# Causal attention of the first half placed ahead of the last local attention, and its followers ahead of the second half's

## The diff under test

The first half's causal attention now ends before the last window step's scores, with its output projection, the norm after it and the maps of the next attention moved up as well. The second half's global attention and causal attention lie between the later steps of the first half, and the second half's causal scores and weighting are spread over the first half's expert steps. The exponential of the causal scores moves from the last convolution's evictions into the evictions of window step 6 (counted from 0). Each window's inverse deviation (`window_rstd`) is taken ahead of the convolution's evictions instead of after the first, except in step 5. `mqa_scores` and ScalarE's `mqa_weigh` are divided in two. The rotation yields between its parts, and the second half's causal work is no longer cut.

```diff
-CUT_SCORES, CUT_WEIGH = (11, 13), (8, 12)
+CUT_SCORES, CUT_WEIGH = (11, 13), (8,)
-        NORMS = [("lnga", 0), ("ln0", 0), ("lnga", 1), ("ln0", 1), ("ln1", 0), ("rms1", 0), ("rms2", 0),
+        NORMS = [("lnga", 0), ("ln0", 0), ("ln1", 0), ("rms1", 0), ("lnga", 1), ("rms2", 0), ("ln0", 1),
...
             def att0_channels(s):
                 to_channels("att0", s, qkv(s, 256), groups, Y4, [("att0_done", s + 1)],
-                            [("win_done", ITERS), ("moe_used", 4 * s)])
+                            [("moe_used", 4) if s else ("stat_used", ITERS)])
...
# TensorE
             window_kv(7)
+            att0_channels(0)
+            att0_wo(0)
+            ln1_stats(0)
             local_output(1)
             patch_output(1)
+            mqa_maps(0)
             lnga_stats(1)
+            mqa_scores(0)
             global_kv(1)
-            att0_channels(0)
-            class_output(1)
-            ln0_stats(1)
-            att0_wo(0)
-            ln1_stats(0)
-            att0_qkv(1)
-            mqa_scores(0)
-            att0_gate(1)
             mqa_weigh(0)
             att1_mo(0)
+            class_output(1)
             rms2_stats(0)
+            ln0_stats(1)
             router(0)
+            att0_qkv(1)
+            att0_gate(1)
             first_expert(0)
...
# ScalarE
-            def conv_evac(i, beside=None, rstd_at=0, exp_at=2):
+            def conv_evac(i, beside=None, exp_at=2, rstd_at=-1):
+                if i > 0 and rstd_at < 0:
+                    window_rstd(i - 1)
...
-            kv_evac(6)
-            conv_evac(7, {0: lambda: att_exp("att0", 0, 4, 16 ** -0.5)}, exp_at=3)
+            kv_evac(6, {3: lambda: att_exp("att0", 0, 4, 16 ** -0.5)})
+            conv_evac(7, exp_at=3)
...
-            experts(0, 0, 8, lambda: att_exp("att0", 1, 4, 16 ** -0.5))
-            experts(0, 1)
+            experts(0, 0)
+            experts(0, 1, 1, lambda: att_exp("att0", 1, 4, 16 ** -0.5))
...
# VectorE
             softmax_shift("att0", 4)
+            softmax_scale("att0", 0, 4)
+            run(att_w, CUT_WEIGH[0])
             window_scores(6)
-            softmax_scale("att0", 0, 4)
             window_output(6)
-            run(att_w, CUT_WEIGH[0])
-            window_scores(7)
-            run(att_w, CUT_WEIGH[1] - CUT_WEIGH[0])
-            window_output(7)
-            local_out(1)
-            norm_dve("lnga", 1, yT, xT, LC, EPS_LN, drained=[("proj_ready", 8)])
             run(att_w)
             done("att0", 0)
+            window_scores(7)
+            att0_gated(0)
+            add_to_h("wo", 0, Y4)
+            window_output(7)
+            ln1(0)
+            local_out(1)
+            rms1(0)
+            norm_dve("lnga", 1, yT, xT, LC, EPS_LN, drained=[("proj_ready", 8)])
+            mqa_softmax(0)
             global_attention(1)
-            att0_gated(0)
+            att1_add(0)
             class_token(1)
+            rms2(0)
             norm_dve("ln0", 1, hT, xT, CH, EPS_LN, drained=[("gkv_ready", 16)])
-            add_to_h("wo", 0, Y4)
-            ln1(0)
-            rms1(0)
+            router(0)
             att, att_w = att0_scores(1), att0_weigh(1)
-            run(att, 2)
-            mqa_softmax(0)
-            run(att, CUT_SCORES[0])
-            att1_add(0)
-            rms2(0)
-            router(0)
...
+            def beside_scores(n):
+                run(att, (1, 1, 1, 1, 1, 1, 4, 2, 2)[n] if n < 9 else 1)
+
+            def beside_weigh(n):
+                if n == 0:
                     run(att)
                     softmax_shift("att0", 4)
-                elif n == 10:
+                elif n == 1:
+                    centre_v()
+                elif n == 2:
                     softmax_scale("att0", 1, 4)
-                elif n > 10:
-                    run(att_w, 1)
-
-            experts(0, 0, between)
-            experts(0, 1, lambda n: run(att_w, 1) if n else centre_v())
+                else:
+                    run(att_w, 3 if n == 3 else 1)
+
+            experts(0, 0, beside_scores)
+            experts(0, 1, beside_weigh)
```

More of the change, by code:

```diff
@@ L570, in ln1_stats, with mqa_maps @@
                 norm_stats("ln1", s, hT, CH, lambda c: [("wo_used", 4 * s + 2 * c + 2)], [("wo_used", 4 * s + 4)])
-            def mqa_scores(s):
-                t_ = mqa_of[s]
+            def mqa_maps(s):
                 linear("mq", s, w_mq, yT, CH, Y4, lambda c: [norm("rms1", s, "out", c + 1)],
@@ L590, in mqa_scores @@
                 last.then_inc(sem("mv_ready"), 1)
+            def mqa_scores(s):
+                t_ = mqa_of[s]
                 pe.wait_ge(sem("mk_used"), 2 * s + 2)
@@ L878, in _ @@
             retention_qk(0, range(2, 5))
+            mqa_maps(1)
             mqa_scores(1)
@@ L1108, in mqa_exp, with mqa_transposed @@
                 A(t_.p3[:, :, 0:T], t_.p3[:, :, 0:T], ACT.Exp, scale=QC ** -0.5).then_inc(sem("att1_exp"), 1)
-            def mqa_weigh(s):
+            def mqa_transposed(s):
                 t_ = mqa_of[s]
@@ L1116, in mqa_weigh @@
                       ACT.Copy).then_inc(sem("mpT_used"), 1)
+            def mqa_weigh(s):
                 for b in range(4):
@@ L1222, in _ @@
             global_kv(0)
-            conv_evac(5, {0: lambda: ga_exp(0), 2: lambda: class_output(0), 3: lambda: ln0(0)}, 1, 4)
+            conv_evac(5, {0: lambda: ga_exp(0), 2: lambda: class_output(0), 3: lambda: ln0(0)}, 4, 1)
             att0_qkv(0)
@@ L1228, in _ @@
             conv_evac(6, exp_at=3)
-            kv_evac(6)
-            conv_evac(7, {0: lambda: att_exp("att0", 0, 4, 16 ** -0.5)}, exp_at=3)
+            kv_evac(6, {3: lambda: att_exp("att0", 0, 4, 16 ** -0.5)})
+            conv_evac(7, exp_at=3)
             kv_evac(7)
             window_rstd(7)
+            att0_channels(0)
             window_exp(7)
+            norm_squares("ln1", 0, hT, CH, lambda c: [("wo_used", 2 * c + 2)])
+            norm_means("ln1", 0, CH)
             local_output(1)
+            norm_rstd("ln1", 0, CH)
+            norm_rstd("rms1", 0, CH)
             patch_output(1)
             lnga_squares(1)
+            mqa_maps(0)
             norm_means("lnga", 1, LC)
@@ L1239, in _ @@
             lnga_affine(1)
+            mqa_exp(0)
             global_kv(1)
-            att0_channels(0)
+            mqa_transposed(0)
             ga_exp(1)
+            mqa_weigh(0)
             class_output(1)
+            att1_output(0)
             ln0(1)
-            att0_output(0)
+            router(0)
             att0_qkv(1)
-            mqa_scores(0)
-            ln_exp_table()
-            mqa_exp(0)
             att0_gate(1)
-            ln_exp_table()
-            mqa_weigh(0)
-            att1_output(0)
-            router(0)
             combine(0)
-            experts(0, 0, 8, lambda: att_exp("att0", 1, 4, 16 ** -0.5))
-            experts(0, 1)
+            experts(0, 0)
+            experts(0, 1, 1, lambda: att_exp("att0", 1, 4, 16 ** -0.5))
             ln_exp_table()
@@ L1261, in _ @@
             att0_output(1)
-            mqa_scores(1)
+            mqa_maps(1)
             retention_v(0)
             mqa_exp(1)
+            mqa_transposed(1)
             mqa_weigh(1)
@@ L1384, in window_products @@
                 dve.wait_ge(sem("rstd10"), i + 1)
-                link(V.scalar_tensor_tensor(out=q_win, in0=st[:, 0:C], scalar=st10[:, NJ:NJ + 1],
-                                            in1=bias_row[:, 2 * C:3 * C], op0=ALU.mult, op1=ALU.add))
+                V.scalar_tensor_tensor(out=q_win, in0=st[:, 0:C], scalar=st10[:, NJ:NJ + 1],
+                                       in1=bias_row[:, 2 * C:3 * C], op0=ALU.mult,
+                                       op1=ALU.add).then_inc(sem("stat_used"), 1)
+                dve.wait_ge(sem("stat_used"), i + 1)
                 prod3 = prodW.rearrange("p (j n) -> p j n", j=NJ)
@@ L1558, in rotate @@
                                      sn[:, :, h_:d].unsqueeze(2).to_broadcast(half), ALU.mult))
+                yield
                 link(V.tensor_tensor(xv, xv, cs.unsqueeze(2).to_broadcast([P, T, nh, d]), ALU.mult))
                 link(V.tensor_tensor(xv, xv, pv, ALU.add))
+                yield
             def weighted(product, reduce, cuts):
@@ L1626, in att0_scores @@
                 link(V.tensor_tensor(q[:, :, 128:192], q[:, :, 128:192], q[:, :, 192:256], ALU.mult))
-                rotate(q[:, :, 0:64], 4, 16, rope[:, 0], rope[:, 1])
                 yield
-                rotate(q[:, :, 64:128], 4, 16, rope[:, 0], rope[:, 1])
-                yield
-                yield from scores(q[:, :, 0:64], q[:, :, 64:128], 4, CAUSAL, cuts=CUT_SCORES)
+                yield from rotate(q[:, :, 0:64], 4, 16, rope[:, 0], rope[:, 1])
+                yield from rotate(q[:, :, 64:128], 4, 16, rope[:, 0], rope[:, 1])
+                yield from scores(q[:, :, 0:64], q[:, :, 64:128], 4, CAUSAL, cuts=CUT_SCORES if s == 0 else ())
             def att0_weigh(s):
                 q = qkv(s, 256)
```

(4 more changed lines are left out.)

## The program it belongs to

```python
h = tok(x)                               # local and global attention: 17 tokens per image
h = h + attn0(layernorm(h))              # causal attention, rotary, gated output, W_o
X = layernorm(h)
X1 = X + mqa(rmsnorm(X, g1))             # four query heads, one key and value head
h = h + X1 + moe(rmsnorm(X1, g2))        # router, 8 experts (top 2 weigh), one shared expert
h = h + retention(layernorm(h))
h = h + ternary_mlp(layernorm(h))
```

## Where the time went without the edit

| | |
|---|---|
| Time, median of 3 runs | 1004.6 us (1001.89 to 1005.36) |
| Profiled execution, its own time | 1004.17 us |
| Profiled execution, span | 1002.4 us |
| TensorE matmul busy | 882.7 us (88%) |
| VectorE busy | 509.1 us (51%) |
| ScalarE busy | 267.6 us (27%) |
| GpSimd busy | 84.8 us (8%) |
| Mean granted TensorE clock | 0.937 of full speed |

### Profiler output for the unedited kernel

One profiled execution on the slowest core, in us unless ns is written; L12 is line 12 of the kernel. 1 busy time (PEld: TensorE's weight loads), 2 busy tenths in 40 slices (PEclk: granted clock), 3 DMA queues, 4 the chain that ended last, 5 costly groups with the idle time before them and its releaser, 6 DMA issues. The chain is left out here.

```text
span 1002.4 us, 13533 instructions
## 1 busy us (share of the span) xinstructions
PE 882.7 (88%) x5740; PEld 657.3 (66%) x5740; DVE 509.1 (51%) x851; ACT 267.6 (27%) x575; POOL 84.8 (8%) x84
## 2 busy tenths in 40 slices
PE   6999999999999983558877999998877999999978
PEld 3768768686585763456555777765664777767756
DVE  2151551615578796495575677747153222366130
ACT  1222322243432221133532211132233111124331
POOL 0304304300402240000000000000000000000000
PEclk9999999999999997687977999998878999999999
DMA  9421321301102000521000000000000002000000
GB/s 313 138 73 37 109 68 41 109 1 41 71 1 72 1 1 0 231 110 53 23 2 1 1 0 1 1 1 1 2 2 0 1 1 79 6 1 1 12 12 22
DMA packets 11877, 41.04 MB, mean 41 GB/s; under 512 B 1776, under 2 KB 4828, under 8 KB 11432
## 3 DMA queue, kind: packets, MB, share of 16 engines
q1 hardware_dynamic: 11816, 40.17, 11.4%
HBM read 39.05 MB, written 1.11 MB: 40 GB/s over the span
## 5 line engine op out<-in xcount | busy, mean ns | idle before, releaser
L657 PE MATMUL ps<-yT,arena 128*128 128x272 f32 x576 | 151.4, 408 | 3.0 <-DVE arena L1856 1.5
L396 PE MATMUL ps<-arena 128*128 128x384 f32 x384 | 138.0, 504 | 9.2 <-DMA arena<-x_rest_dram 9.2
L414 PE MATMUL ps<-arena 128*128 128x257 f32 x576 | 130.5, 387 | 7.0 <-ACT arena L961 5.5
L657 PEld LDWEIGHTS ps<-yT,arena 128*128 128x128 f32 x576 | 109.6, 195 | 36.2 <-issue 12.9
L414 PEld LDWEIGHTS ps<-arena 128*128 128x128 f32 x576 | 111.0, 193 | 26.4 <-ACT arena L961 6.3
L396 PEld LDWEIGHTS ps<-arena 128*128 128x128 f32 x384 | 75.1, 196 | 60.6 <-issue 14.8
L1855 DVE TENSOR_TENSOR arena<-arena,ps 128x272 f32<-128x272 f32 x64 | 27.8, 435 | 105.4 <-ACT arena L1147 102.6
L1147 ACT ACTIVATE arena<-ps 128x272 f32<-128x272 f32 x72 | 28.3, 397 | 187.9 <-PE ps L657 187.8
L696 PE MATMUL ps<-arena 128*128 128x272 f32 x288 | 77.0, 394 | 0.0
L961 ACT ACTIVATE arena<-ps 128x514 f32<-128x514 f32 x72 | 42.9, 598 | 87.3 <-PE ps L414 78.0
L696 PEld LDWEIGHTS ps<-arena 128*128 128x128 f32 x288 | 55.4, 192 | 11.7
(11 more groups left out here) (286 smaller groups left out, 1243.5 us busy)
## 6 DMA issues: line engine op xcount, KB each, us to landing
arena<-x_main_dram SPq DMA_DIRECT2D x24, 768.0 KB
arena<-experts_dram SPq DMA_DIRECT2D x9, 768.0 KB, 11.8
arena<-x_rest_dram SPq DMA_DIRECT2D x24, 114.0 KB
arena<-w_dram SPq DMA_DIRECT2D x2, 1024.0 KB, 6.5
out_dram<-hT SPq DMA_DIRECT2D x4, 272.0 KB, 2.5
wattn<-attn_qkvg_dram SPq DMA_DIRECT2D x1, 1024.0 KB, 10.3
wtok<-l_qkv_dram SPq DMA_DIRECT2D x1, 768.0 KB
arena<-w_conv_dram SPq DMA_DIRECT2D x1, 512.0 KB
```

Source lines behind the costliest of these rows:

```text
L396: mm(ps[:, g % 2, 0:CONV_N], w_conv[:, kk, m * P:(m + 1) * P], x_main[r][:, kk, :], start=(kk == 0), stop=False)
L414: last = mm(ps[:, b + s, 0:KVN], patch_emb[:, kk, j * P:(j + 1) * P], w_kvc[:, kk, s, 0:KVN], start=(kk == 0), stop=(kk == 1))
L657: last = mm(ps[:, 2 + 2 * (n % 2) + w, 0:CH], w_exp[:, n // 2, w, k, (n % 2) * P:(n % 2 + 1) * P], yT[:, k, cols(s, c)], start=(k == 0), s ...
```

## Measured

The kernel now needs 2.5% less time.

The changed kernel takes 978.45 us (median, 976.29 to 979.22); the kernel before took 1003.35 us in the same comparison. The ratio is 0.9747, with a 95% interval from 0.9721 to 0.9773: 24.9 us less. The profiled execution took 979.22 us, with a span of 977.4 us. One execution of a later experiment, the changed kernel without its deferral, took 1532.98 us at a mean granted TensorE clock of 0.553, while its other five took 993.30 to 996.17 us, and ratios leave such an execution out.

A forecast was written before the change was run, and what follows sets the result against it. The prediction took a chain passing between VectorE and TensorE to bound the kernel, not either engine's total work. Minus 21, minus 6, plus 6, plus 4 gave minus 17 us, so 987 us, between 974 and 999.

The forecast's parts named there:

- the 21 us of the second half's causal work: Second half's rotation and eleven scores, ahead of the add to the first half's router, move into expert steps: minus 21 us.
- The wait before the last local attention: TensorE's 24.8 us wait, partly filled by earlier projection, norm and maps; with earlier inverse deviations credited 6 us, an estimate.
- the blocked evictions: Causal exponential inside the seventh window's evictions, input complete only at 340.0: TensorE stops some 10 us, about 6 us net.
- The expert steps, charged with 4 us: Second set of expert steps: VectorE carries all 17 weightings, 34.5 us, the longest at the end; about 4 us more.
- the way to the other side: Evictions delay the last window 10 us; VectorE limits 36 expert steps at 3.9 us, another 23 us: near 1011; slower 0.09.

## Review

### Why the forecast came out on the right side and which step of it failed

The forecast was 987 us, 17 us less than before, in a range of 974 to 999; the kernel took 978.45, which is 24.9 us less.

**The main cause.** The gain is made by three parts together, and none of the three pairs comes near it. The parts are the new window steps (causal attention of the first half ended ahead of the last local attention, inverse deviations ahead of the evictions), the new order (second half's maps and gate behind the first half's router) and the deferral (the second half's causal start, 21 us of VectorE, moved beside the expert steps). With all three the kernel is 24.9 us faster. With the deferral alone it took 1003.99 us, against 1002.21 before. With the new window steps alone it took 999.20, and with these and the deferral 999.65. With the new order and the deferral, but the old window steps, it took 1001.69, against 1001.62 before. With the new window steps and the new order, but without the deferral, it took 994.35. Put in last, each part is worth much more than by itself: by these medians some 23 us for the window steps, 21 for the order and 16 for the deferral.

The new window steps let the first half's second attention start early (its normed input is ready at about 434 us). The new order lets TensorE use that lead: the second half's maps and gate, about 20 us of TensorE, no longer stand ahead of that attention, and its maps start at 434.6 instead of 491.1 us. These maps and the gate, put behind the first half's router, hide its 6.6 us on VectorE. They leave no shadow for the second half's causal start, which needs their result: put ahead of the router again, it waited 16.1 us for them, and TensorE then waited 19.5 us for the router. From the last local attention to the experts it is 131.6 us before and 91.4 after; from this 40 us the later end of the local attention (12.1 us) is to be taken off, and 28 remain, of which the expert steps and what follows give back 3. What the new order does by itself was not run, nor was the router ahead of the causal start without spreading this over the expert steps.

**The step that failed: the 21 us of the second half's causal work, said to leave the path to the router.** The forecast took VectorE's busy time between 491.8 and 520.9 us for time on the path, because it stood ahead of the add that leads to the router in VectorE's order. It was in TensorE's shadow: with this work alone taken away, VectorE waited 21.0 and 10.1 us for TensorE in its place, and the kernel was 1.8 us slower in the median, with an interval that includes no change (1.0020, 0.9995 to 1.0045). In the new order the same work does lie on the path: the kernel takes 994.35 us with it ahead of the router and 978.45 without, so 16 us. The forecast did not name the order of the halves as a source of gain at all. That its largest term came out near what the deferral is worth in the new order was luck.

**The wait before the last local attention, credited with 6 us together with the earlier inverse deviations.** TensorE's waits there went from 24.8 to 18.6 us in sum. That has the size of the credit but is no saving by itself, since the local attention ended 12.1 us later, which was not foreseen. The new window steps alone, with the cost of the blocked evictions in them, measured 3 us (0.9964, interval 0.9941 to 0.9987). They gain because the first half's causal tail, projection and norm leave the stretch behind the local attention: with the new window steps alone it is 114.8 us from there to the experts, instead of 131.6.

**The blocked evictions, charged with 6 us net.** The stop came at the place named, of 8.3 us against some 10 forecast. Its net cost is not settled. At the end of the last window's maps the changed kernel is 3.4 us behind the one before. With the causal exponential behind the evictions the median is 974.86 us, 3.6 lower, but the intervals overlap, and in the traces the experts begin only 1.3 us earlier. The stop then moved to the next convolution (5.8 us), where the inverse deviation, placed ahead of the evictions, waits for VectorE.

**The expert steps, charged with 4 us.** They took 120.1 instead of 117.7 us, so 2.5 us more, with VectorE busy for 100.9 of 120 us. VectorE did not become the limit of all 36 steps, which was the way to the other side. That rival's price does not add up as written: 36 steps at 3.9 instead of 3.27 us cost 22.7 us more, and with the 4 us of evictions not absorbed this gives 1010 or 1014 us (with the 4 us already charged taken out or left in), not 1011.

### What to carry to other kernels

An engine's busy time in front of a step is on the path only if the step's other inputs are there earlier; look at what the next wait would be once the work is gone. Here 21 us of work, taken away alone, only turned into waits for another engine. Where two independent halves share engines in a fixed order, it paid here to put the other half's long TensorE work behind the instruction that starts a VectorE chain, and to move out of the way the VectorE work that this uncovered. Such parts can each be worth little or nothing alone, so a change that does nothing by itself is not thereby shown to be useless.

### What the runs showed of the hardware

A wait can cost TensorE time twice. After the 11.1 us without work before 399.6 us, the 68 records of the causal transposes took 3.90 us; in the kernel before, the same group at 659.6 us, after a dense stretch, took 2.20. Their stretches in the changed kernel and in the one before (length; busy time and instructions of PE, PEld, DVE, ACT, POOL; granted clock; DMA share; GB/s):

```profile
388.00:400.00 12.00, 0.89 (x11) 0.49 (x11) 11.17 (x16) 0.42 (x2) 0.00 (x0) 0.52 0.00 0
399.00:404.00 5.00, 3.90 (x68) 3.71 (x68) 4.87 (x5) 1.20 (x4) 0.00 (x0) 0.50 0.00 0
400.00:418.00 18.00, 13.68 (x98) 11.08 (x95) 12.95 (x20) 3.29 (x7) 0.00 (x0) 0.65 0.00 1
```

```profile
659.00:663.00 4.00, 3.32 (x72) 2.77 (x72) 1.70 (x5) 1.84 (x5) 0.00 (x0) 1.00 0.02 4
```

The granted clock was 0.52 in the wait, 0.50 while the 68 records ran, 0.65 in the 18 us from 400 us on, and 1.00 in the dense case: at the lower level, 1.2 GHz, in the first and at 2.4 GHz in the other. The Trainium skill, "TensorE: Matmul & The Clock Gate", section "What's actually happening", names these two levels, for an idle and a busy array; the trace agrees, with 3.90 against 2.20 us for the same records.

A wait of that length was not needed for it. At 633.9 us in the changed kernel, behind the expert steps, the same group for the second half took 3.56 us after waits of only 1.5 and 1.7 us. With the causal exponential behind the evictions, and the same two waits, it took 2.20:

```profile
634.50:635.50 1.00, 1.00 (x24) 1.00 (x23) 0.00 (x0) 0.00 (x0) 0.00 (x0) 0.50 0.00 0
```

```profile
632.65:634.85 2.20, 2.20 (x69) 2.13 (x69) 0.21 (x1) 0.72 (x2) 0.00 (x0) 1.00 0.04 7
```

The clock was 0.50 in the first and 1.00 in the second; what made the difference, no run here shows.

A VectorE product with two inputs in the arena took twice as long beside GpSimd. In the changed kernel the product of 128x832 in the causal weighting of the first half took 2.04 us while GpSimd had an instruction from 378.64 to 381.99 (the profile's spans on GpSimd are rough); the same product of the second half, with GpSimd idle, took 1.02. The product of 128x768, which began just before that GpSimd instruction, took 0.97, against 0.95 in the second half. Timelines of VectorE and, in the second row, GpSimd:

```profile
378.53 0.97 DVE L1610 TENSOR_TENSOR arena<-arena 128x768 f32<-128x768 f32 x1
378.64 3.35 POOL L1326 TENSOR_TENSOR arena<-arena 128x1152 f32<-128x1152 f32 x1
380.83 2.04 DVE L1610 TENSOR_TENSOR arena<-arena 128x832 f32<-128x832 f32 x1
...
610.85 0.95 DVE L1610 TENSOR_TENSOR arena<-arena 128x768 f32<-128x768 f32 x1
614.42 1.02 DVE L1610 TENSOR_TENSOR arena<-arena 128x832 f32<-128x832 f32 x1
```

The Trainium skill, "SBUF — State Buffer", section "Who interferes with whom", says that a VectorE instruction with two SBUF inputs contends with a GpSimd instruction that reads SBUF, and that the later one is blocked in full. The trace agrees: 381.99 plus 1.02 is 383.01, and the later product ended at 382.87, while the one that began first was not held up.
